# Causal attention: the four probability-value products of a batch issued together, one step later

**Trace summary.** How to read it: one execution, slowest core, us unless ns; L and a number is a source line. 1 busy time by engine, 2 the same in 40 slices (tenths; PEclk the granted TensorE clock), 3 DMA queues, 4 the chain that set the end, 5 groups by cost and what they waited for, 6 DMA issues and landing times.

```text
span 1358.7 us, 20839 instructions
## 1 busy us (share of the span) xinstructions
PE 845.5 (62%) x5172; PEld 534.5 (39%) x5188; DVE 706.7 (52%) x1636; ACT 466.7 (34%) x1004; POOL 389.4 (29%) x394
## 2 busy tenths in 40 slices
PE   2448888887872299985777773213877878870000
PEld 1124555444531133322655562112666767750000
DVE  5366666665624244424566545798443444436343
ACT  2315666565631034432242320000555555540000
POOL 7500000000034111110111110001655555537775
PEclk7759999999996699995999987555888998885555
DMA  3655544445245747741221210000555555673443
GB/s 107 198 69 58 59 53 51 50 49 55 30 145 200 174 110 157 163 117 45 69 64 54 85 32 31 0 0 12 151 156 156 158 166 146 147 132 112 139 136 112
DMA packets 150597, 134.06 MB, mean 99 GB/s; under 512 B 58016, under 2 KB 136384, under 8 KB 150048
## 3 DMA queue, kind: packets, MB, share of 16 engines
q1 hardware_dynamic: 136784, 99.97, 32.4%
q0 software_dynamic: 12240, 33.44, 10.8%
q10 hardware_dynamic: 1536, 0.20, 0.1%
HBM read 92.95 MB, written 40.00 MB: 98 GB/s over the span
## 4 chain that ended last, share of the span: by engine, by line
PE 35%; issue 29%; DVE 13%; DMA 9%; POOL 6%; SPq 4%; ACT 2%; DVEq 1%; POOLq 0%; ACTq 0%
PE ps L1091 6%; PE ps L1103 5%; PE ps L866 4%; DMA step_region<-y_rows,step_region 3%; PE ps L1097 3%; DMA weights_region<-in_x 3%; DVE step_region L1672 3%; PE ps L996 2%; POOL step_region L1840 1%; DVE step_region L1631 1%; DVE step_region L1630 1%; PE ps L835 1%; PE ps L857 1%; PE ps L837 1%; SPq L475 1%
## 5 line engine op out<-in xcount | busy, mean ns | idle before, releaser
L1819 POOL DMA_INDIRECT step_region<-x_d,step_region x159 | 151.4, 952 | 235.0 <-DVE step_region L1642 180.6
L1347 DVE TENSOR_REDUCE weights_region<-ps 128x2 f32<-128x512 f32 x256 | 162.9, 683 | 57.6 <-PE ps L700 57.1
L1652 DVE COPY step_region<-ps 128x256 f32<-128x256 f32 x159 | 67.5, 425 | 156.4 <-PE ps L1097 153.6
L1091 PE MATMUL ps<-step_region 128*128 128x128 f32 x636 | 114.3, 308 | 52.7 <-issue 49.5
L1150 ACT ACTIVATE weights_region<-ps 128x1024 f32<-128x1024 f32 x128 | 129.0, 1023 | 38.0 <-PE ps L740 36.7
L1091 PEld LDWEIGHTS ps<-step_region 128*128 128x128 f32 x636 | 102.7, 216 | 81.8 <-issue 64.9
L700 PE MATMUL ps<-weights_region 96*128 96x256 bf16 x512 | 93.3, 293 | 63.8 <-DMA weights_region<-in_x 48.9
L1103 PE MATMUL ps<-weights_region,step_region 128*128 x318 | 109.7, 430 | 0.2 <-DVE step_region L1659 0.2
L1840 POOL DMA_INDIRECT step_region<-y_rows,step_region x96 | 96.5, 1005 | 41.7 <-issue 25.3
L1292 ACT ACTIVATE step_region<-weights_region 128x256 f32 x159 | 65.2, 410 | 122.0 <-DVE step_region L1624 74.9
L1747 POOL TENSOR_TENSOR weights_region<-weights_region 8x256 bf16<-8x256 f32 x32 | 20.0, 626 | 286.2 <-ACT weights_region L1136 286.2
(11 more groups left out here) (215 smaller groups left out, 1512.3 us busy)
## 6 DMA issues: line engine op xcount, KB each, us to landing
y_rows<-step_region SPq DMA_DIRECT2D x159, 128.0 KB
weights_region<-in_w SPq DMA_DIRECT2D x4, 2048.0 KB, 8.1
weights_region<-in_w SPq DMA_DIRECT2D x16, 512.0 KB, 4.0
step_region<-x_d SPq DMA_DIRECT2D x16, 256.0 KB, 3.5
step_region<-in_cond SPq DMA_DIRECT2D x16, 256.0 KB, 4.1
q_parts<-weights_region SPq DMA_DIRECT2D x24, 128.0 KB, 2.5
k_parts<-weights_region SPq DMA_DIRECT2D x24, 128.0 KB, 2.3
weights_region<-q_parts SPq DMA_DIRECT2D x16, 192.0 KB
```

The lines of the kernel that those rows point to most:

```text
L1091: mm = pe.matmul(ps[:, HIDDEN + r % 2, 0:128], w1_now[:, r % 2, c * 128:(c + 1) * 128], x_turned[:, r % 2, c, :], start=c == 0, stop=c == ...
L1347: dve.tensor_reduce(neg_max[:, r % RING, :, h], ps[:, h % 2, :].rearrange("p (c t) -> p c t", c=KC), AX.X, ALU.max, negate=True).then_inc( ...
L1819: pool.indirect_dma_start(x_rows[:, r % AHEAD, :], None, x2_d, bass.IndirectOffsetOnAxis(ap=tile_token[:, r % AHEAD:r % AHEAD + 1], axis=0 ...
```

**Timings so far.**

- time, median of 3: 1367.6 us
- span of the profiled execution: 1358.7 us
- TensorE matmul busy: 845.5 us (62%)
- VectorE, ScalarE, GpSimd busy: 706.7, 466.7, 389.4 us
- causal stage, first to last product L866: 476.6 to 605.8 us of the span
- L866, union of 128 instructions: 67.1 us busy, mean 609 ns

**Task.**

```python
# h = 16 heads of d = 16, g = 4 key/value groups, s = 128
q = jnp.einsum('bse,hed->bhsd', x, Wq) + bq[None, :, None, :]
kg = jnp.einsum('bse,ged->bgsd', x, Wk) + bk[None, :, None, :]
vg = jnp.einsum('bse,ged->bgsd', x, Wv) + bv[None, :, None, :]
k = jnp.repeat(kg, per, axis=1)
v = jnp.repeat(vg, per, axis=1)
scores = jnp.einsum('bhqd,bhkd->bhqk', q, k) * (1.0 / np.sqrt(d))
scores = jnp.where(causal[None, None, :, :], -jnp.inf, scores)
attn = jax.nn.softmax(scores, axis=-1)
out = jnp.einsum('bhqk,bhkd->bhqd', attn, v)
```

**Modification.** The four products of a batch are issued in one go in the next step, after the first score product of batch b+2 and before the first keyed product, and signal once. ScalarE waits once for them before its first exponential of the step, and copies their bank in group 1 instead of group 0, so after that exponential. SyncE's and VectorE's code is unchanged.

```diff
@@ -858,13 +858,15 @@
                           q_a[0:ROWS, r % RING_A, HG * g:HG * (g + 1), :].rearrange("p j s -> p (j s)"),
                           start=False, stop=True).then_inc(a_keyed, 1)
 
-            def attend_a(b, r, g):
-
-                pe.wait_ge(a_exp, G * b + g + 1)
-                if g == 0 and there(b - 1):
+            def attend_a(b, r):
+
+                pe.wait_ge(a_exp, G * b + G)
+                if there(b - 1):
                     pe.wait_ge(a_copied, b)
-                pe.matmul(ps[32 * g:32 * g + 32, PV, :], v_a[:, r % RING_A, g, :], probs_a[:, g, :],
-                          start=True, stop=True).then_inc(a_pv, 1)
+                for g in range(G):
+                    mm = pe.matmul(ps[32 * g:32 * g + 32, PV, :], v_a[:, r % RING_A, g, :], probs_a[:, g, :],
+                                   start=True, stop=True)
+                mm.then_inc(a_pv, 1)
 
             def turn_y_a(b):
                 pe.wait_ge(a_copied, b + 1)
@@ -879,22 +881,20 @@
             def step(b, r):
                 if there(b + 1):
                     turn_max_a(b + 1, r + 1)
-                if there(b - 1):
-                    attend_a(b - 1, r - 1, G - 1)
                 if there(b + 2):
                     pe.wait_ge(a_op_in[(r + 2) % RING_A], 7 * 16 * (lap_a(b + 2, r + 2) + 1))
                 for g in range(G):
                     if there(b + 2):
                         score_a(b + 2, r + 2, g)
+                    if there(b - 1) and g == 0:
+                        attend_a(b - 1, r - 1)
                     if there(b):
                         keyed_a(b, r, g)
-                        if g >= 1:
-                            attend_a(b, r, g - 1)
                     if there(b - 1) and g == 2:
                         turn_y_a(b - 1)
 
             causal_steps(pe, step)
-            attend_a(B - 1, B - 1, G - 1)
+            attend_a(B - 1, B - 1)
             turn_y_a(B - 1)
 
 
@@ -1207,12 +1207,12 @@
                         if there(b - 1):
                             act.wait_ge(a_max_in[k], 48 * lap_of(b + 1, r + 1, 2))
                         act.activation(max_split_a[:, k, 0, :], ps[0:H, 7, 0:S], ACT.Copy).then_inc(a_max_first, 1)
-                    if there(b - 1) and g == 0:
+                    if there(b - 1) and g == 1:
                         copy_pv(b - 1)
                     if there(b):
                         act.wait_ge(a_keyed, G * b + g + 1)
-                        if there(b - 1):
-                            act.wait_ge(a_pv, G * b + g - 3)
+                        if there(b - 1) and g == 0:
+                            act.wait_ge(a_pv, b)
                         act.activation(probs_a[:, g, :], ps[:, 2 + g % 2, :], ACT.Exp).then_inc(a_exp, 1)
                     if there(b + 1) and g == 0:
                         act.wait_ge(a_max_rest, b + 2)
@@ -1224,7 +1224,7 @@
                                           max_split_a[:, k, p, :]).then_inc(a_max_in[k], 16)
 
             def copy_pv(b):
-                act.wait_ge(a_pv, G * b + G)
+                act.wait_ge(a_pv, b + 1)
                 if there(b - 1):
                     act.wait_ge(a_y, b)
                 act.activation(pv_a[:, :], ps[:, 6, :], ACT.Copy).then_inc(a_copied, 1)
```

**Predicted.** The prediction took the causal stage's loop of copy, loads and next first score as the bound: twelve steps 1.8 us longer, +21 us, less about 7.5 us elsewhere, sum +14 us, giving 1382 us, range 1367 to 1401.

**Effect.** Run time went up by 1.2%.

The changed kernel takes 1380.63 us (median of four runs, 1376.7 to 1387.47), the kernel before 1367.93 us beside it. The ratio is 1.0117, with a 95% interval of 1.0071 to 1.0162: slower, by 12.7 us between the medians and 16 us by the ratio. The profiled executions differ by 18.2 us, 1376.9 against 1358.7 us of span.

A forecast was written before the change was run, and what follows sets the result against it.

The forecast's parts named there:

- That four products on four column groups overlap: Causal stage, TensorE: a batch's four fp32 products issued together take 1.15 us instead of about 3.9 us a step.
- That TensorE's saving would lie off the path: Causal step: TensorE's own work falls from 8.42 to about 5.7 us, but the step's end moves to the load chain.
- The sum of the loop: Causal step: first score to copy 3.8 us plus copy to landed v load 6.4 us makes 10.2 us, against 8.42.
- the clock term: Causal stage: TensorE, waiting almost half of a step, may lose some clock; no size given.
- the load term: Causal step: from the copy of b-1's output to the landed v load of b+3, 6.4 us.
- That TensorE might lose some clock: Causal stage: TensorE, waiting almost half of a step, may run at less clock; no size given.
- That the steps without a load give back 7.5 us: Causal stage: the first step with products and the last three have no such load and save about 7.5 us.
- The rival, that SyncE would keep up and the steps fall to 6.2 us: Causal stage: load chain much shorter than read, 14 steps of 2.2 us less, about 1337 us; faster given 0.12.

The follow-up runs named there:

- the gate split and the weights elsewhere: Changed kernel with only SyncE's v load waiting for the copy, q and k loads for b-1's keyed products, expert weights loaded in the third attention: 1335.79 us.
- the gate split and the weights left in place: Changed kernel with SyncE's q and k loads waiting for b-1's keyed products, only the v load for the copy: 1357.83 us, ratio 0.9937.

**Why the prediction was right, and which terms cancelled.**

**The main cause.** The kernel became slower because the loads of batch b+3 wait for the copy of batch b-1's output, and the change moved that copy from 0.7 us to about 4 to 5 us after the step's first score, while the next step's first score waits for those loads. The step of the causal stage grew from 8.43 to 10.40 us. With q and k loads no longer waiting for the copy, and nothing else altered, the changed kernel took 1357.83 us, 0.6% less than the kernel before, where it had been 1.2% slower; the same edit in the kernel before did nothing (ratio 0.9997). With the copy alone put back ahead of ScalarE's first exponential it took 1359.66 us.

**That four products on four column groups overlap: right.** 1.15 us was forecast for the four, from the first attention's blocks; at full clock they took 0.99 to 1.06 us, against 3.9 us one by one. At the lower clock they took 1.9 us.

**That TensorE's saving would lie off the path: right.** It was busy 18 us less in the twelve steps (100.36 to 82.29), and waited 32 us for the v load.

**The sum of the loop: right in total, by two errors that cancelled.** From first score to end of copy 3.8 us were forecast. In the step whose score and products ran at full clock it was 3.87 us (537.64 to 541.51), in the one before at the lower clock 5.17 us (526.46 to 531.63). From the copy to the landed v load 6.4 us were forecast; it was 5.9 and 5.7 us (531.63 to 537.50, 541.51 to 547.21). The load chain was taken from the kernel before, where the three q issues took longer (1.98 against 1.44 us) and the v load a median of 2.6 instead of 2.3 us. A loop of 10.2 us was forecast and 10.40 measured, because the clock term that was left out (0.73 us, below) and the load term that was too long by 0.5 to 0.7 us went opposite ways. That part of the agreement is luck.

**That TensorE might lose some clock: right in kind, left out of the sum.** The granted clock was 0.82 in the twelve steps, where it had been 1.00: it moves between the two levels of 1.2 and 2.4 GHz, and TensorE had waited about 2 to 5 us for the loads in a step. With eight unused products filling the wait it was 0.99, the steps 9.67 us and the kernel 1373.12 us. So of the 1.97 us that a step grew, about 0.7 us is clock and 1.2 us the wait itself; with the wait filled the clock did not fall. The Trainium skill, "TensorE: Matmul & The Clock Gate", Part 1, describes the same: the engine is throttled by default and activity releases it. The trace agrees.

**That the steps without a load give back 7.5 us: right.** The steps before the first copy gave back 0.6 us (19.05 to 18.44) and those after the thirteenth 7.35 us (22.69 to 15.34), 8.0 us together. With 23.7 us lost in the twelve steps, where 21 were forecast, the stage grew by 15.8 us, where 14 were forecast. The profiled executions lie 18.2 us apart because the changed one also reached the stage 4.36 us later, in the first attention, and was 1.9 us shorter behind it; the change touches neither part. By the medians the kernel grew by 12.7 us, by the ratio 16. That the forecast of 1382 us came so near to the measured 1380.63 is partly luck, as single executions spread from 1376.7 to 1387.47 us.

**The rival, that SyncE would keep up and the steps fall to 6.2 us: fell.** But it told what the stage can do without the gate: with the gate split and the weights elsewhere the steps were 6.46 us and the kernel took 1335.79 us; steps of 6.2 us and 1337 us had been named for that case. The kernel before took 1362.57 us beside this run, so on the scale of the forecast it is 1342 us. With the gate split and the weights left in place the steps were 8.28 us: the weights were a second limit, which the rival had left out.

**What to carry to other kernels.**

When a step is reordered, follow each semaphore whose signal moves later to everyone who waits for it, the load queue too; here an untouched line of SyncE turned a saving of 18 us of TensorE time into a loss. Compare the slack of that waiter (here 1.1 us between landing and need) with the delay (3 us or more). And let a load wait for the last reader of its own buffer, not for one late signal that covers all buffers of a slot.

**What the runs showed of the hardware.**

Eight instructions of four fp32 products with 32 columns of weights each, on four column groups, took as long together as one product alone: 0.99 against 0.98 us.

Seven loads that wait for one signal cost 5.7 to 5.9 us from signal to landing, though the last is only 32 KB: 3.4 to 3.6 us are SyncE issuing them one after another, and 2.2 to 2.3 us the last one's landing. With the weights' transfers gone from the stage (78 instead of 128 GB/s) its median stayed at 2.3 us. On that floor the Trainium skill, "DMA: Bandwidth & Descriptors", in "Anatomy of one DMA", has a fixed cost of about 2.0 us a transfer, fitted on transfers that GpSimd issues; the trace has 2.1 us at the least for these of SyncE.

More work made the kernel faster: with 104 extra products (eight in each of 13 steps) of 512 columns, put where TensorE waited, it took 1373.12 us instead of 1380.63, and the twelve steps 116.06 us instead of 124.85. What changed with it was the granted clock, from 0.82 to 0.99; the v load took a median of 2.3 us to land in both.
